# Key rows of each head made on VectorE instead of GpSimd, in an attention and expert kernel

### What is the reference?

```python
xn = _layernorm(x)                                  # x: 8 x 512 x 512, f32
# attention: 8 heads of 64, 2 key heads, rotary embedding, causal
out = softmax(where(causal, q @ k.T * scale, NEG)) @ v
qp, kp = q[..., :3] @ dirs, k[..., :3] @ dirs       # one number per head and token
geo_out = softmax(where(causal, qp[..., :, None] * kp[..., None, :], NEG)) @ v
out = out + scales * (geo_out - out)
s = out.reshape(Bn, Tn, Cn) @ Wo
# expert part: top 2 of 8 experts, sparse additions to W
g = silu(xn @ W.T + contributions_of_the_chosen_experts(xn))
return x + s * g
```

### What was edited?

The multiplication that makes KG goes from GpSimd to VectorE, with the same waits on its inputs. On VectorE it stands behind the four mixed weights (`combine`) of the step and ahead of the low part of x; the first two heads' rows stand behind the running maxima of the first batch. GpSimd keeps its wait for `c_made`, and goes from it straight to the inverse deviation and the low parts.

```diff
 gpsimd:
-            def one_head_rows(g):
-
-                n, h = g // H, g % H
-                if h == 0:
-                    work_emptied(pool, ("tk", n))
-                if g >= 3:
-                    pool.wait_ge(gs_full, (g - 2) * 3)
-                pool.tensor_scalar(KG[g % 3][0:24, :], KRX[n % 2][0:24, :], onehot[0:24, h:h + 1], None, ALU.mult) \
-                    .then_inc(kg_made, 1)
...
             for i in range(NI):
                 low(0, i)
-            one_head_rows(0)
-            one_head_rows(1)
             inverse_deviation(NI)
...
                 if 0 <= g < NG - 2:
                     pool.wait_ge(c_made, (g + 1) * NI)
                     pool.sem_inc(passed, 1)
-                if 0 <= g < NG - 2:
-                    one_head_rows(g + 2)
                 t = tile_at(g - 1, R_NORM)
...
 vector:
+            def one_head_rows(g):
+
+                n, h = g // H, g % H
+                if h == 0:
+                    work_emptied(dve, ("tk", n))
+                if g >= 3:
+                    dve.wait_ge(gs_full, (g - 2) * 3)
+                dve.tensor_scalar(KG[g % 3][0:24, :], KRX[n % 2][0:24, :], onehot[0:24, h:h + 1], None, ALU.mult) \
+                    .then_inc(kg_made, 1)
...
                 if now:
                     combine(g, 1)
                     combine(g, 0)
+                if 0 <= g < NG - 2:
+                    one_head_rows(g + 2)
                 if route_at(g) is not None:
                     take_counts(b)
                 t = tile_at(g, R_XT)
...
             geo_extremes(0)
+            one_head_rows(0)
+            one_head_rows(1)
             choices(0)
```

### What does the profiler show before the change?

One profiled execution on the slowest core, in us unless ns is written; L12 is line 12 of the kernel. 1 busy time (PEld: TensorE's weight loads), 2 busy tenths in 40 slices (PEclk: granted clock), 3 DMA queues, 4 the chain that ended last, 5 costly groups with the idle time before them and its releaser, 6 DMA issues.

```text
span 1109.3 us, 19565 instructions
## 1 busy us (share of the span) xinstructions
PE 1001.7 (90%) x6584; PEld 842.2 (76%) x6584; DVE 723.6 (65%) x1689; ACT 605.3 (55%) x1732; POOL 458.4 (41%) x411
## 2 busy tenths in 40 slices
PE   2868998998998989998998989888999999999997
PEld 2756787887877877887877878776888888877775
DVE  3594776776776776776776677749444444445777
ACT  2134787787776776776776778756111211113332
POOL 3051244244356455456456243434322223206764
PEclk9787999999999999999999999978999999999999
DMA  8201131231211211121210102347554544449997
GB/s 244 91 1 58 66 107 57 106 105 58 70 49 22 58 43 22 50 50 22 53 47 13 30 20 101 149 148 245 171 161 156 160 159 161 159 147 321 382 394 258
DMA packets 66463, 130.72 MB, mean 118 GB/s; under 512 B 14175, under 2 KB 23583, under 8 KB 65657
## 3 DMA queue, kind: packets, MB, share of 16 engines
q1 hardware_dynamic: 48608, 93.41, 24.0%
q0 software_dynamic: 17760, 36.07, 11.5%
HBM read 76.40 MB, written 53.04 MB: 117 GB/s over the span
## 4 chain that ended last, share of the span: by engine, by line
PE 55%; DVE 16%; ACT 14%; DMA 8%; issue 4%; POOL 1%; SPq 0%; DVEq 0%; POOLq 0%; ACTq 0%
PE O L838 7%; PE sg L1023 5%; PE sg L1024 4%; PE sg L1022 4%; ACT PT L1112 4%; PE work L713 4%; PE cb L713 4%; PE work L730 4%; PE sg L799 3%; PE work L732 3%; PE work L731 3%; DVE NM L1382 3%; DMA FA<-ao_d 3%; ACT GT L1123 2%; PE sg L800 2%
## 5 line engine op out<-in xcount | busy, mean ns | idle before, releaser
L619 POOL TENSOR_SCALAR KG<-KRX,onehot 24x512 fp32r<-24x512 f32 x64 | 100.2, 1565 | 305.2 <-DVE PT L1401 296.2
L1112 ACT ACTIVATE PT<-sg,NM 128x512 f32<-128x512 f32 (+3 forms) x256 | 135.2, 539 | 130.7 <-DVE NM L1382 130.7
L838 PE MATMUL O<-V,CTS 128*128 128x64 f32 x1280 | 173.0, 276 | 0.0
L838 PEld LDWEIGHTS O<-V,CTS 128*128 128x128 f32 x1280 | 165.8, 198 | 2.4
L694 POOL DMA_INDIRECT XG<-xn_d,TLI x71 | 73.5, 1036 | 168.1 <-PE work L713 84.2
L1382 DVE TENSOR_REDUCE NM<-sg 128x1 f32<-128x512 f32 (+3 forms) x256 | 116.3, 475 | 36.9 <-PE sg L801 35.4
L1123 ACT ACTIVATE GT<-sg,NMG 128x512 f32<-128x512 f32 (+3 forms) x256 | 137.3, 550 | 2.6 <-PE sg L816 2.6
L1401 DVE SCALAR_TENSOR_TENSOR PT<-GT,RR,PT 128x512 f32<-128x512 f32 (+3 forms) x256 | 134.3, 546 | 2.3
L1131 ACT ACTIVATE CTS<-cb 128x384 f32<-128x384 f32 (+1 forms) x192 | 105.7, 550 | 16.9 <-PE cb L713 16.7
L799 PE MATMUL sg<-K,QT 128*128 128x512 f32 (+3 forms) x256 | 102.2, 400 | 8.7 <-ACT PT L1112 6.4
L730 PE MATMUL work<-WXH,XTH 128*128 128x512 f32 (+1 forms) x256 | 95.8, 374 | 15.8 <-DVE XTL L1306 15.8
(11 more groups left out here) (247 smaller groups left out, 2451.4 us busy)
## 6 DMA issues: line engine op xcount, KB each, us to landing
y_d<-YG SPq DMA_DIRECT2D x71, 256.0 KB, 2.0
xn_d<-XN SPq DMA_DIRECT2D x32, 256.0 KB, 2.0
upd_d<-DP SPq DMA_DIRECT2D x16, 512.0 KB, 2.7
DP<-upd_d SPq DMA_DIRECT2D x4, 2048.0 KB, 10.4
FX<-in_L_attn_x SPq DMA_DIRECT2D x32, 256.0 KB, 8.7
out<-FO SPq DMA_DIRECT2D x32, 256.0 KB, 7.6
X<-in_L_attn_x SPq DMA_DIRECT2D x28, 256.0 KB, 2.7
ao_d<-DP SPq DMA_DIRECT2D x14, 512.0 KB, 3.6
```

The source lines that it names most:

```text
L838: last = pe.matmul(O[:, i, :], CTS[:, g % 2, o:o + P], V[:, n % 3, j, h // REP, :], start=j == 0, stop=j == i)
L1112: act.activation(PT[g % 2][:, OFF[i]:OFF[i] + w], SG[bank][:, at_:at_ + w], ACT.Exp, bias=NM[:, g % 2, i:i + 1], accum_out=LS[:, g % 2, 0, ...
```

### How long did it take before?

| what | before |
|---|---|
| time, median of three | 1110.21 us |
| profiled execution | 1111.02 us |
| its span | 1109.3 us |
| TensorE busy | 1001.7 us (90%) |
| VectorE busy | 723.6 us (65%) |
| ScalarE busy | 605.3 us (55%) |
| GpSimd busy | 458.4 us (41%) |
| KG, line 619, GpSimd, 64 times | 100.2 us, 1565 ns each |

### Faster or slower?

New time over old: 0.9898, so faster.

The changed kernel took 1101.05 us (median of six runs, 1098.38 to 1104.09); the kernel before took 1111.09 us (median of six, 1110.18 to 1115.90). The ratio, which is formed from the single runs and is not the quotient of the two medians, is 0.9898, with a 95% interval of 0.9873 to 0.9924, so between 8 and 14 us were gained. The profiled execution took 1098.38 us with a span of 1096.6 us. It is one of the quicker ones, and the two spans lie 12.7 us apart where the medians lie 10.0 us apart.

What follows compares the result with a forecast made beforehand. No one engine was taken as the limit in the attention steps, but a chain through TensorE, VectorE and ScalarE, once per batch also GpSimd. 1110.2 - 10.5 - 1.5 + 2.4 gave about 1100.6 us, between 1095 and 1107.

Steps and rivals of the forecast that it cites:

- The chain: Attention stage, once per batch: TensorE waits for GpSimd's low key parts behind KG; about 0.3 us of wait would remain.
- The term of 10.5 us: Seven steps with the key rows: taking KG out of GpSimd's chain saves 1.5 us each, 10.5 us off.
- VectorE's price: Added operation in 62 attention steps, 0.55 us each: mostly absorbed, about 2 us lost in seven or eight full steps.
- The rival: 31 steps without VectorE idle time: VectorE is the limit, 17 us less 10.5, about 1117 us; slower given 0.06.
- Keeping the low parts away from VectorE's rotation: GpSimd's other low parts move away from VectorE's rotation, worth perhaps 1 or 2 us more.
- At the start 0.4 us: Start of the kernel: VectorE's added operation costs some 0.4 us.

### Why was the prediction right, and which of its terms were not?

The main cause of the measured gain, 1111.09 to 1101.05 us, is the place of the key rows (KG) in GpSimd's order in one step of each batch. There GpSimd was released by VectorE's last mixed weights and multiplied the key rows for 1.56 us ahead of the low key parts for which TensorE stood waiting. This step is called step 5 here; its length is counted from VectorE's ratio of one head to that of the next. Four further kernels show the cause; in their series the kernel before took 1113.39 us. With the multiplication left on GpSimd and only put behind the low parts the kernel took 1103.59 us (ratio 0.9919). With that done in step 5 of each batch alone it took 1106.82 us (0.9958). With a multiplication of the same size put back into step 5 of the changed kernel it took 1109.62 us (0.9974), and with a shorter one, of 0.82 us, 1101.02 us (0.9904). The changed kernel's ratio is 0.9898. By these ratios the order alone is worth about 9 of about 11 us in all steps and nearly 5 in step 5 alone, and the multiplication put back takes about 8.5 us away again; each of these is uncertain by 3 to 4 us either way.

The forecast of 1100.6 us, between 1095 and 1107, held. Its mechanism was right, but that its sum came within 0.5 us is luck: the main term was about twice too large, a price that was set against it was nil, and about 4 us of the measured gain are not in it, 1 us of clock and 3 us that no trace assigns to the change.

1. **The chain was the right one.** The forecast read from the chain of waits that TensorE waits for GpSimd's low key parts once per batch, and that the key rows stand in that chain. The wait fell from 1.81 to 0.34 us in the step shown, from 10.9 to 2.1 us over six batches; 0.3 us had been forecast to remain.

2. **The term of 10.5 us was mis-sized: seven times 1.5 us.** It took the whole shortening of the wait for the shortening of the step. Step 5 went from 13.12 to 12.49 us, 0.63 us, and all seven from 88.30 to 82.95 us, 5.35 us, of which 0.64 us belong to the clock (item 3). Behind the wait stood a second limit: TensorE's next transposes need a bank that ScalarE has to empty first, and ScalarE, busy without a break, came to it 0.79 us later. A delay of 0.82 us put into GpSimd's part of the changed kernel cost step 5 nothing (12.50 us), one of 1.62 us cost 0.63 us. What had been missed was to ask what TensorE would meet next when the wait was gone. The timeline of the kernel before, in the step shown, had the answer:

```profile
333.01 0.66 ACT L1096 ACTIVATE K<-work 128x512 fp32r<-128x512 f32 x1
...
334.35 0.60 PE L713 MATMUL work<-ident,XN 128*128 128x128 f32 x4
```

ScalarE's copy of the key rows (K), which empties that bank, ended at 333.67 us, and the transposes of x that need it started at 334.35 us. So they could move forward by at most about 0.7 us, however early the low parts came.

3. **The wait also cost clock, which the forecast left out.** In one of the seven steps of the trace before, at 409 us, TensorE stood idle for 1.82 us, and soon after it went on it ran at a granted clock of 0.50, the 1.2 GHz level, for over 3 us. That step took 13.76 us where its neighbours took 13.12, and the following one 11.10 us where its neighbours took 10.6, 1.1 us together. With the multiplication of full size put back, three of the seven steps were at a mean of 0.87 or 0.88, and seven batches took 570.05 us, against 568.14 us before and 561.96 us in the changed kernel. In the four traces without the long wait (the changed kernel, the one with a delay of 0.82 us, and the two with the key rows behind the low parts on GpSimd) every step 5 was at 1.00: none of 28, against four of 14 with the long wait. The Trainium skill, "TensorE: Matmul & The Clock Gate", section "What's actually happening", says that the slow clock is the default and that activity lifts it; the trace agrees, with 0.50 behind the idle 1.82 us, and shows that most of the like waits were not hit.

4. **VectorE's price, put at 2 us, was nil.** The operation took 0.47 us, 62 times, but seven batches took 561.96 us with it on VectorE and 562.56 us with it on GpSimd behind the low parts. The rival by which VectorE would be the limit in every second step, with 1117 us, is refuted by the same two numbers.

5. **Keeping the low parts away from VectorE's rotation, forecast at 1 to 2 us, gave 0.9 us, all in one step.** The rotation is the four VectorE operations that apply the rotary embedding to a tile. In a step of the third batch its first multiplication fell from 1.02 to 0.82 us, and the step from 11.21 to 10.94 us. The next step became as much longer: the two together took 20.49 us before and 20.47 us after, so nothing was gained there. The Trainium skill, "SBUF — State Buffer", section "SBUF: two separate sides", says that GpSimd and VectorE share a pair of ports, taken as a lock, when VectorE has two inputs in SBUF and GpSimd reads SBUF too. The trace fits it for this multiplication, which in the kernel before started at 314.05 us, while the low parts ran to 314.39 us. It does not fit everywhere: a multiplication that ran wholly beside the key rows on GpSimd took 1.05 us, only 0.23 us more, and the measurement decides. In the seventh batch, where there is no further tile to normalise, more was at stake. The second multiplication of the rotation, first before and then after:

```profile
643.97 2.45 DVE L1325 TENSOR_TENSOR rt<-QR,rope 128x320 f32<-128x320 f32 x1
```

```profile
637.40 1.56 DVE L1311 TENSOR_TENSOR rt<-QR,rope 128x320 f32<-128x320 f32 x1
```

It takes 0.48 us where GpSimd does not work beside it. GpSimd's low parts ran beside it for 1.96 us before (644.11 to 646.07) and for 1.2 us after (637.40 to 638.61). The step went from 10.14 to 9.24 us. With the key rows behind the low parts on GpSimd it took 9.46 us, and where they were moved in step 5 alone it stayed at 10.12.

6. **At the start 0.4 us were expected to be lost, and about 0.5 us were gained.** From the second multiplication of the fourth rotation to the first maximum went 17.46 us before and 16.94 us after. The three traces with the first key rows on GpSimd lie at 17.46 to 18.15 us, the three with them on VectorE at 16.94 to 17.10. VectorE's bound on the logits took 0.63 us beside GpSimd's key rows and 0.18 us without them.

Put together, seven batches account for 6.2 us: 4.7 for the shorter waits, 1.1 for the clock behind one of them and 0.9 for the rotation, less about 0.5 us by which other steps became longer. The start adds about 0.5 us, of the 10.0 us between the medians. What remains, about 3 us, could not be traced to the change. The two traces also differ by 1.1 us in the start before any key row is made, and by 2.0 us in the last head's values, where the changed kernel's trace was granted 1.00 and the other 0.50. Such differences come and go: the last batch took 54.8 to 60.5 us in the traces of the kernel before, the changed one and the four variants, at granted clocks of 0.95 to 0.85, and of two kernels with a median of 1101 us one had 54.8 us there and the other 59.8.

The mean granted clock of whole executions says that the change may shift those odds. In the series of the four variants the kernel before had 0.956 to 0.969 in its 32 runs, and its time went with it: 1112.48 to 1119.27 us in the three runs at 0.956, 1104.93 us in the one at 0.969. The kernel with the delay of 0.82 us, which is as fast as the changed one, had 0.966 to 0.974 in its nine runs, and the changed kernel itself 0.967 to 0.976 in its six. So part of the gain goes with a higher clock. Only one execution of each kernel has a trace, and in these the clock behind TensorE's long wait accounts for about 1 us of it; where the rest of the clock was gained stays open.

### What carries over to other kernels?

When an engine that is mostly idle stands on the chain once per batch, look at the order of its work after the release: what others wait for goes first, and moving the other work behind it on the same engine may already be enough. Before counting a whole wait as gain, look in the same timeline for the next thing that the released engine needs, and from whom; the gain ends at the gap to that one. An operation put back in two different sizes shows where this second limit lies. A small term that was only guessed, as the rotation's, can sit in a single step: look for the one instruction that takes several times its usual time.

### What did the runs show of the hardware?

- The key rows (24 x 512) took 1.56 us on GpSimd and 0.47 us on VectorE. On GpSimd the operation that was put back took 0.82 us with 192 columns and 1.62 us with 512. A straight line through these two, an estimate, is 2.5 ns per column and about 0.34 us beside it, so that a smaller operation saves less than its share.
- The rotation's multiplications on VectorE were not held up alike by all of GpSimd's work. In the seventh batch of the kernel before, the first took 1.05 us, wholly beside the multiplication of the key rows (642.58 to 644.13 us), where 0.82 us is usual. The second took 2.45 us beside the low parts, where 0.48 us is usual, and ended 0.35 us after them.
- An idle time of 1.8 us on TensorE was followed by a granted clock of 0.50 in one batch and not in the others, in the same trace; with the multiplication of full size put back into the changed kernel, waits of 1.87 us were followed by it in three batches of seven. The timeline of TensorE in the kernel before:

```profile
416.61 0.94 PE L713 MATMUL work<-ident,DP 128*128 128x128 f32 x4 [1.82 <-POOL DP L591]
417.34 1.06 PE L713 MATMUL work<-ident,XN 128*128 128x128 f32 x4
```

And two stretches of a microsecond behind it, in the table by stage:

```profile
418.00:419.00 1.00, 1.00 (x7) 0.91 (x6) 0.00 (x0) 0.74 (x2) 1.00 (x1) 0.50 0.00 0
...
421.00:422.00 1.00, 1.00 (x6) 0.83 (x5) 0.97 (x3) 0.00 (x0) 0.78 (x1) 1.00 0.03 1
```

The same four transposes of low parts took 0.66 us in the batch before, where a wait of 1.81 us stood ahead of them as well, and took 0.94 us here. At 421 us the clock is back at 1.00, the 2.4 GHz level.
